# A graph attention layer on one core: the aggregation signals GpSimd by thirds instead of once per bucket

## The diff under test

The semaphore `s_agg` counts thirds, not buckets: TensorE increments it after the last matmul of each third. GpSimd waits ahead of tile 0 for the first third of bucket b-2, ahead of tile 6 for the second, ahead of tile 12 for the third. VectorE's two waits still ask for the whole aggregation, with three times the count.

```diff
             for b in range(NB):
-                if b >= 2:
-                    pool.wait_ge(s_agg, b - 1)
                 for k in range(tiles_in(b)):
+                    if b >= 2:
+                        for m, ks in enumerate(pieces(tiles_in(b - 2))):
+                            if k == ks.start or (k == ks.stop and m == 2):
+                                pool.wait_ge(s_agg, 3 * (b - 2) + m + 1)
                     q = b * T + k
                     pool.indirect_dma_start(
...
             def bucket_onehot(b):
                 if b >= 2:
-                    dve.wait_ge(s_agg, b - 1)
+                    dve.wait_ge(s_agg, 3 * (b - 1))
...
             def finish_bucket(b):
-                dve.wait_ge(s_agg, b + 1)
+                dve.wait_ge(s_agg, 3 * (b + 1))
...
                     for k in range(ks.start, ks.stop):
                         last = T_.matmul(bank[0][:, 0:MW], O[:, at + k, :], G[:, at + k, 0:MW], start=(k == 0), stop=(k == n - 1))
+                        if k == ks.stop - 1:
+                            last.then_inc(s_agg, 1)
                         if b < 2 and k in ranks_within:
                             rank(1, RANK_CUTS[b] + ranks_within.index(k))
-                last.then_inc(s_agg, 1)
```

## What the kernel has to compute

```python
h = jnp.maximum(_layernorm(x, axis=-1), 0.0)
# layer 0, for each of the 4 heads
z = h @ W[hd].T
e = jax.nn.leaky_relu(s_src[edge_src] + s_dst[edge_dst], SLOPE)
...
ex = jnp.exp(e - m[edge_dst])
den = jax.ops.segment_sum(ex, edge_dst, num_segments=N)
alpha = ex / jnp.maximum(den[edge_dst], 1e-09)
msg = alpha[:, None] * z[edge_src]
outs.append(jax.ops.segment_sum(msg, edge_dst, num_segments=N))
...
# layer 1
xt = jnp.einsum('ni,rio->rno', x, weight)
messages = xt[edge_type, col]
out = jax.ops.segment_sum(messages, row, num_segments=num_nodes)
return jax.nn.relu(out + bias)
```

## The kernel as it stood

| what | before |
|---|---|
| time, median of 3 runs | 1183.24 us |
| profiled execution, its own time / span | 1183.75 us / 1181.9 us |
| busy TensorE / VectorE / GpSimd / ScalarE | 78% / 72% / 67% / 40% |
| layer-0 gathers (L444), 416 | 399.5 us busy, first at 64.3 us, last at 593.6 us |
| layer-1 gathers (L459), 406 | 384.7 us busy, first at 643.06 us |
| chain that ended last, by engine | GpSimd 38%, TensorE 36%, issue 14%, DMA 5%, VectorE 4% |
| chain from 144 to 391 us | TensorE: L1312, L1218, L1332 in turn |
| chain from 391.12 to 540.43 us | GpSimd: gathers L444 and their gaps |
| chain from 551.69 to about 638 us | mostly TensorE again |

### One profiled run, no edit

How to read it: one execution, slowest core, us unless ns; L and a number is a source line. 1 busy time by engine, 2 the same in 40 slices (tenths; PEclk the granted TensorE clock), 3 DMA queues, 4 the chain that set the end, 5 groups by cost and what they waited for, 6 DMA issues and landing times.

```text
span 1181.9 us, 21411 instructions
## 1 busy us (share of the span) xinstructions
PE 919.6 (78%) x4573; PEld 674.2 (57%) x4573; DVE 850.6 (72%) x2426; ACT 468.2 (40%) x979; POOL 796.5 (67%) x841
## 2 busy tenths in 40 slices
PE   7975999999999999989995776766765565556552
PEld 6633677777777877777774544544443443334431
DVE  8657688988988899898884778778685444444533
ACT  3800466766767666564674333333320000000000
POOL 2167677777777777777701777777777777777770
PEclk9957899999999999999998888788787778886775
DMA  6464465665655656556522333333333333333355
GB/s 190 138 200 124 122 192 163 189 189 163 202 177 164 214 161 215 165 174 193 146 90 92 108 108 106 109 106 106 109 106 110 107 111 108 110 109 107 111 95 125
DMA packets 63034, 165.88 MB, mean 140 GB/s; under 512 B 16390, under 2 KB 30054, under 8 KB 59688
## 3 DMA queue, kind: packets, MB, share of 16 engines
q0 software_dynamic: 40048, 111.15, 34.2%
q1 hardware_dynamic: 21384, 52.80, 12.8%
q10 hardware_dynamic: 1488, 0.72, 0.3%
HBM read 131.70 MB, written 33.30 MB: 140 GB/s over the span
## 4 chain that ended last, share of the span: by engine, by line
POOL 38%; PE 36%; issue 14%; DMA 5%; DVE 4%; ACT 2%; DVEq 0%; POOLq 0%; ACTq 0%
POOL G L459 27%; PE bank L1312 12%; POOL G L444 11%; PE bank L1332 9%; PE bank L1218 7%; DMA G<-xt_table,idx 4%; PE bank L1388 4%; ACT hn L1021 1%; PE bank L1145 1%; PE bank L1177 1%; DVE scratch L716 1%; PE bank L1185 1%; DVE G L872 1%; DVE Ls L586 1%; DMA G<-z_table,idx 0%
## 5 line engine op out<-in xcount | busy, mean ns | idle before, releaser
L459 POOL DMA_INDIRECT G<-xt_table,idx x406 | 384.7, 948 | 172.2 <-issue 119.4
L444 POOL DMA_INDIRECT G<-z_table,idx x416 | 399.5, 960 | 134.7 <-issue 128.5
L1388 PE MATMUL bank<-G,scratch 128*128 128x256 f32 x812 | 303.3, 502 | 189.4 <-DMA G<-xt_table,idx 182.4
L1388 PEld LDWEIGHTS bank<-G,scratch 128*128 128x128 f32 x812 | 178.0, 247 | 246.9 <-issue 160.5
L954 DVE TENSOR_TENSOR U<-U,bank 128x256 f32 x416 | 173.8, 418 | 196.1 <-PE bank L1388 181.4
L1312 PE MATMUL bank<-G,scratch 128*128 128x260 f32 x832 | 197.6, 395 | 24.7 <-DVE G L872 24.7
L586 DVE TENSOR_SCALAR Ls<-iota,plo,dig 125x128 f16<-125x128 f16 x800 | 187.8, 333 | 30.1 <-PE bank L1218 30.1
L1312 PEld LDWEIGHTS bank<-G,scratch 128*128 128x128 f32 x832 | 159.4, 195 | 54.8 <-issue 29.8
L994 ACT ACTIVATE Hs<-step,nphi 125x418 f16<-125x418 f16 (+1 forms) x400 | 189.6, 554 | 0.0
L1332 PE MATMUL bank<-U,hT 128*128 128x256 f32 x800 | 177.1, 379 | 1.0 <-ACT hT L1085 1.0
L1332 PEld LDWEIGHTS bank<-U,hT 128*128 128x128 f32 x800 | 150.7, 190 | 21.9 <-issue 0.8
(11 more groups left out here) (220 smaller groups left out, 517.2 us busy)
## 6 DMA issues: line engine op xcount, KB each, us to landing
xt_table<-U SPq DMA_DIRECT2D x25, 1024.0 KB, 5.5
X<-xt_table SPq DMA_DIRECT2D x832, 1.0 KB
rows<-lof_rows SPq DMA_DIRECT2D x22, 544.0 KB
X<-xt_table ACTq DMA_DIRECT2D x448, 1.0 KB
G<-z_table,idx POOLq DMA_INDIRECT x416
G<-xt_table,idx POOLq DMA_INDIRECT x406
z_table<-U SPq DMA_DIRECT2D x25, 132.0 KB, 1.9
xs<-in_x_dram SPq DMA_DIRECT2D x4, 768.0 KB, 10.5
```

Of the source, the lines that this page charges most:

```text
L444: pool.indirect_dma_start(G[:, b % 2 * T + k, :], None, z_table, bass.IndirectOffsetOnAxis(ap=idx0[:, q:q + 1], axis=0),).then_inc(s_g[b % ...
L459: pool.indirect_dma_start(G[:, t % (RB * K), 0:D], None, xt_table, bass.IndirectOffsetOnAxis(ap=idx1[:, t:t + 1], axis=0),).then_inc(s_g1[ ...
L1388: T_.matmul(bank[k % AB][:, 0:D], O[:, slot, :], messages1, start=True, stop=True).then_inc(s_agg1, 1)
```

## On the chip

About level: a run takes 0.33% less time than it did.

With the change the kernel takes 1179.27 us (median; 1177.83 to 1181.19) against 1183.24 us before (1179.41 to 1186.56). The ratio is 0.9967, 95% interval 0.9957 to 0.9977: faster by a third of a per cent, 3.97 us by the medians. The scatter has shrunk too: the slowest execution fell by 5.4 us, the fastest by 1.6 us.

A forecast was written before the change was run, and what follows sets the result against it. TensorE was taken to bound the kernel up to 391 us, GpSimd to 543 us, then TensorE again. A 4.2 us lead plus 0.4 us extra gave 4.6 us: likeliest 1178.6 us, range 1175.5 to 1182.0.

The forecast's parts named there:

- The sum of the holds: GpSimd's three waits on the aggregation cost 0.60 + 2.91 + 0.73 = 4.24 us beyond the ordinary 0.30 us gap.
- Up to 391 us TensorE works without a pause.: In the loop up to 391 us TensorE is the chain, so an earlier gather brings nothing there.
- All three waits vanish.: The first six of seventeen tiles end some 5 us before the last, so gathers should run 4.2 us ahead.
- VectorE's 5.5 us of standing can take the whole lead.: From the third wait to 543 us VectorE stands five times for gathers, 5.5 us, more than the 4.2 us lead.
- The gain is passed on to the end.: TensorE is the chain again to 638 us, then layer-1 gathers follow the last table store, keeping the 4.2 us.
- The strongest counter-case: From 551 to 638 us, some 10% lower granted clock costs 8 to 9 us, about 1187 us; chance of slower 0.05.
- The extra 0.4 us for a slow aggregation.: After the longest idle an aggregation took 9.38 us instead of 7.69; up to 1.7 us could go, a quarter counted.

## Review

### Why the prediction was right

The prediction was 1178.6 us with 1175.5 to 1182.0; measured were 1179.27 us. It forecast a gain of 4.6 us, and 3.97 us came; the difference lies within the interval of the measured gain (2.7 to 5.1 us, from the ratios 0.9977 and 0.9957).

**The main cause.** A bucket is 17 gathers that fill one half of the ring `G`, and a hold is the time by which a wait of GpSimd for TensorE is longer than the usual gap. From about 391 to 540 us GpSimd's gathers pace the kernel, one bucket after another without a hold, and the start of the layer-1 gathers follows the start of bucket 16's gathers by 229.5 to 230.7 us in all eight kernels that were traced. The change lets GpSimd arrive there earlier, because no wait for a whole aggregation holds it on the way. How much earlier was traced best with thirds for buckets 2 to 19, where TensorE stood as before within 0.4 us: 4.26 us at bucket 15. In the one execution of the change itself that was traced, TensorE was 3.41 us later, and 1.41 us were left. With thirds for buckets 2 to 19 and whole buckets behind, the kernel took 1178.26 us, a ratio of 0.9964 to the kernel before; with the finer signals but one wait per bucket it took 1182.31 us, no gain.

**The sum of the holds.** The prediction added up what three waits cost GpSimd beyond the usual gap, at buckets 2, 3 and 15: 0.60 + 2.91 + 0.73 = 4.24 us. Right in size, as the 4.26 us show (a fourth hold, 0.09 us at bucket 12, was left out). In part that is luck: the sum was read from one execution. In the trace of the run with finer signals but whole waits the same three came to 4.24 + 0.05 + 0.75 = 5.04 us. And the terms do not add one by one, as the sum suggests. Thirds for buckets 2 to 7 alone removed the two early holds and gained nothing (1182.39 us, ratio 0.9996): the first whole wait after them took 4.89 us back. Thirds from bucket 8 on alone gained nothing either (1183.24 us, ratio 0.9998): GpSimd was then late by its own work. The reason is that both engines have nearly the same pace, as two aggregations of TensorE and one gather of GpSimd in the kernel before show:

```profile
165.71 7.62 PE L1312 MATMUL bank<-G,scratch 128*128 128x260 f32 x34
187.25 7.62 PE L1312 MATMUL bank<-G,scratch 128*128 128x260 f32 x34
```

```profile
541.98 0.95 POOL L444 DMA_INDIRECT G<-z_table,idx  x1 [0.30 <-issue]
```

While TensorE is the chain, most of its buckets take 21.54 us (for example from 165.71 to 187.25 us) and some 22.07, in the mean 239.13 / 11 = 21.74 us from bucket 2 to bucket 13. GpSimd, when nothing holds it, takes 21.55 us ((541.98 - 391.12) / 7, buckets 15 to 22). So GpSimd gains only some 0.2 us per bucket on TensorE, and a hold early in the loop keeps it out of the next one for many buckets. What GpSimd loses at bucket 3 it never makes up, and what it wins there it keeps only if no later wait takes it away.

**"Up to 391 us TensorE works without a pause."** True only from 144 us on, and that mattered. Ahead of the first two aggregations TensorE waits for VectorE, 6.68 and 7.87 us in the execution before, and goes on at half clock. How long that lasts sets how late TensorE is from then on, and it differs between executions.

**"All three waits vanish."** The prediction let the first third end some 5 us before the whole aggregation, earlier than GpSimd comes. Half right: the early two holds went. In the profiled execution of the change TensorE was 3.41 us later at bucket 13, and the first third itself became the limit: 14 waits with 1.6 us beyond the ordinary gap, and a start of bucket 15 only 1.41 us earlier than before. Laid beside an execution in which TensorE was nearly as late (0.56 us less) and buckets from 8 on were waited for whole, the change is ahead by 4.26 us. That the first third, and not just any earlier signal, carries this is shown in the traces by waiting for the second third ahead of tile 0: with TensorE equally late, bucket 15 started 2.75 us later and layer 1 2.63 us later. The median, 1180.40 us, is 1.1 us longer, which is not clear of the noise.

**"VectorE's 5.5 us of standing can take the whole lead."** VectorE waits for each bucket's gathers, 5.5 us in all between 391 and 550 us before the change. Right: with thirds for buckets 2 to 19 1.4 us were left, so that 4.1 us of the lead of 4.26 went there. With the change 0.6 us were left, but in that execution TensorE's lateness had its part in it.

**"The gain is passed on to the end."** Right: from the aggregation of bucket 22 to the first layer-1 gather it is 70.01 us before and 70.02 us after. The strongest counter-case was a lower granted clock of TensorE in the stretch from 551 to 638 us; the mean there was 0.98 before and 1.00 with the change.

**The extra 0.4 us for a slow aggregation.** This was the step that failed, a small one. One aggregation, at 551.69 us, had taken 9.38 us instead of 7.69; I took that for 1.7 us lost and counted a quarter of it. It had cost about 0.15 us: the next aggregation came 21.36 us later, against 21.21 us in the run with thirds to bucket 19, where the same one took 7.69 us. The gathers set the pace there, so a slow aggregation only eats the pause that would follow it.

**What was not foreseen** is that the gain depends on the execution. Before, a late TensorE delayed GpSimd fully; now it does so only as far as the first third is later than GpSimd. Where a wait binds at bucket 15, GpSimd starts it 7.88 to 7.89 us after TensorE begins the aggregation of bucket 13 with whole waits, and 3.07 us after it with thirds. The fastest executions gained 1.6 us, the slowest 5.4 us. That this is the reason for the smaller scatter fits the traces, but no run isolated it.

### What to carry to other kernels

A wait that guards a ring of buffers should ask for the piece that it overwrites next, not for the whole; the gain is the time that the waiting engine is held before it becomes the one that sets the pace, and it has to be released at every such wait up to there and some buckets beyond. The Trainium skill, "Perfetto Trace Analysis", section "Optimization Strategy", says that the most contended engine can change over the time of a kernel. The trace here agrees: TensorE passes the pace to GpSimd at about 391 us, and only that made holds of GpSimd at 110 and 130 us worth anything. When two engines have nearly the same pace, do not add up holds singly: look for the next wait that would take a lead back.

### What the runs showed of the hardware

- After the pauses ahead of its first two aggregations, 6.5 to 7.3 and 7.9 us long, TensorE resumed at half clock (granted clock 0.50), and the place at which it rose again differed between executions. From the aggregation of bucket 0 to that of bucket 2 it took from 48.63 to 53.69 us, a spread larger than the whole gain, and from there to bucket 13 239.12 to 239.16 us in all eight traces.
- A pause of 1.82 to 1.85 us was followed by a slow aggregation (9.38 us) in some executions and by a usual one (7.69 us) in others; in the kernel before, the window from 551 to 555 us had a granted clock of 0.69.
- Two more waits per bucket on GpSimd that were already satisfied cost nothing that shows: with the change all 45 gaps ahead of tiles 6 and 12, where the added waits stand, were 0.30 us.
